# Gabor stage of a four-layer convolution kernel: rest tiles of two channel pairs mixed in one set of matmuls, passes and roots in another order

## What was changed

The third magnitude tile is no longer mixed in its own body. Matmuls of `py` for it are held back every second body, and there issued together for both channel pairs. For that the channels of odd pairs have their filters laid out with the two rows exchanged (`a ^ par`), so that an odd pair's rest tile adds to `py` quarters 0 and 1 where an even pair's adds to quarters 2 and 3. The magnitudes, the mix weights and the filters are kept for both parities, which doubles the small tensors `mhl`, `w1x`, `fwx` and the load of `fw`. In the last difference pass the direct pass is put in the middle, ahead of its last three products; ScalarE squares the `c` banks ahead of the last two banks, and the third tile's root is taken first. The PE loop runs from a pair's second half to the next one's first, with the first body ahead of it, and the loop over groups and that over pairs become one.

```diff
-X_RE, X_IM, Y_RE, C_HALF, Y_IM, C_ALL = range(1, MARKS + 1)
+X_RE, X_IM, Y_RE, C_HALF, C_ALL, Y_IM = range(1, MARKS + 1)
+ORDER = (2, 0, 1)
+MIX_MAIN = [[(par, t, 2 * (par ^ rest) + t, rest) for rest in range(2) for t in range(2)] for par in range(2)]
+MIX_REST = [(par, 2, 2 * (1 - par) + t, 2 + t) for par in range(2) for t in range(2)]
...
-        mhl = sb("mhl", [P, 2, TILES0, CHUNK], F16, s0)
+        mhl = sb("mhl", [P, 2, 2, TILES0, CHUNK], F16, s0)
...
             def squares(t):
...
+                act.wait_ge(conv_done, t * MARKS + (AHEAD + C_ALL))
+                nc.scalar.activation(sqr[:, 2, :], c_bank[0], ACT.Square).then_inc(c_read, 1)
+                nc.scalar.activation(sqi[:, 2, :], c_bank[1], ACT.Square).then_inc(square_done, 1)
                 act.wait_ge(conv_done, t * MARKS + (AHEAD + Y_IM))
                 nc.scalar.activation(sqi[:, 0, :], re_bank[1], ACT.Square).then_inc(square_done, 1)
                 nc.scalar.activation(sqi[:, 1, :], odd_bank[1], ACT.Square).then_inc(square_done, 1)
-                act.wait_ge(conv_done, t * MARKS + (AHEAD + C_ALL))
-                nc.scalar.activation(sqr[:, 2, :], c_bank[0], ACT.Square).then_inc(c_read, 1)
-                nc.scalar.activation(sqi[:, 2, :], c_bank[1], ACT.Square).then_inc(square_done, 1)
...
             def advance(t):
                 root_of(t, 0)
                 seed(t + 1, 0)
                 root_of(t, 1)
+                root_of(t, 2)
                 seed(t + 1, 1)
-                root_of(t, 2)
...
-            def mix():
-                for part in (((0, 0, 0), (1, 1, 0), (0, 2, 1), (1, 3, 1)), ((2, 2, 2), (2, 3, 3))):
+            def mix(par, joint):
+                for part in [MIX_MAIN[par]] + [MIX_REST] * joint:
                     for wt, h in PRODUCTS:
                         for half in range(2):
                             rows = slice(64 * half, 64 * half + 64)
-                            for tile, phase, unit in part:
+                            for of, tile, phase, unit in part:
                                 last = nc.tensor.matmul(py[32 * phase:32 * phase + 32, half, :],
-                                                        w1x[rows, wt, unit, :], mhl[rows, h, tile, :],
+                                                        w1x[rows, of, wt, unit, :], mhl[rows, of, h, tile, :],
                                                         start=False, stop=True, skip_group_check=True)
...
-                difference_pass(buf, 1)
+                difference_pass(buf, 1, (0, ))
                 pe.wait_ge(conv_done, t * MARKS + (AHEAD + C_HALF))
                 nc.tensor.sem_inc(passed, 1)
                 direct_pass(buf, 1)
+                difference_pass(buf, 1, (1, ))
                 pe.wait_ge(maghl_done, t + 1)
                 pe.wait_ge(w1x_ready, t + 1)
                 if buf == 1:
-                    pe.wait_ge(y_zero, g + 1)
+                    pe.wait_ge(y_zero, i + pair)
                 nc.tensor.sem_inc(passed, 1)
-                mix()
+                mix(1 - buf, buf == 0)
...
+            body(0, 0)
             for run, (g0, g1) in enumerate(CONV_RUNS):
-                with pe.Fori(g0, g1) as g:
-                    with pe.Fori(0, CQ // 2) as i:
-                        for buf in range(2):
-                            body(g, i, buf)
+                with pe.Fori(g0 * CQ // 2, g1 * CQ // 2 - 1) as i:
+                    body(i, 1)
+                    body(i, 2)
+                body(g1 * CQ // 2 - 1, 1)
```

More of the change, by code:

```diff
@@ L21 @@
+import itertools
 import math
@@ L144, in build @@
         mag = sb("mag", [P, TILES0, CHUNK], F32, s0)
-        mhl = sb("mhl", [P, 2, TILES0, CHUNK], F16, s0)
+        mhl = sb("mhl", [P, 2, 2, TILES0, CHUNK], F16, s0)
         patch = sb("patch", [P, 2, 3, TWIDE], F16, s0)
-        fws = sb("fws", [P, FSLOTS, C], F32, s0)
-        fwx = sb("fwx", [P, 2, WSLOTS, C], F16, s0)
+        fwx = sb("fwx", [P, 2, 2, WSLOTS, C], F16, s0)
         w1hl = sb("w1hl", [P, CQ, 2, UNITS * C], F16, s0)
-        w1x = sb("w1x", [P, 2, UNITS, C], F16, s0)
+        w1x = sb("w1x", [P, 2, 2, UNITS, C], F16, s0)
         s0.close()
@@ L213, in build @@
         py16 = py[:, :, :].bitcast(F16)
+        fws = sqr[:, :, :].rearrange("p t n -> p (t n)")[:, 0:2 * FSLOTS * C].rearrange("p (a g m) -> p a g m", a=2, m=C)
         re_bank = [pc[:, 0, :], pc[:, 1, :]]
@@ L399, in _ @@
             sp.dma_start(cst[:, :], const).then_inc(const_in, 16)
-            sp.dma_start(fws[:, :, :].rearrange("p g m -> p (g m)"), fw).then_inc(fw_in, 16)
+            sp.dma_start(fws.rearrange("p a g m -> p (a g m)"), fw).then_inc(fw_in, 16)
             sp.dma_start(wload[:, 0:CQ * UNITS * C], w1).then_inc(w1_in, 16)
@@ L454, in patches @@
                 sp.dma_start(patch[:, buf, 2, 0:LOAD], src).then_inc(x_in[buf], 16)
-                sp.wait_ge(conv_done, t * MARKS + (b * NQ * CQ * MARKS + C_ALL))
+                sp.wait_ge(conv_done, t * MARKS + (b * NQ * CQ * MARKS + Y_IM))
                 for img in range(2):
@@ L738, in seed @@
                 act.wait_ge(conv_done, t * MARKS + (AHEAD + X_RE + ri))
+                act.wait_ge(square_done, t * TILES0 + 2)
                 nc.scalar.activation(odd_bank[ri], re_bank[ri], ACT.Identity).then_inc(seeded, 1)
@@ L900, in _ @@
             ve.wait_ge(fw_in, 16)
-            nc.vector.tensor_reduce(fmax[:, :], fws[:, 0:4, 0:SO].rearrange("p g s -> p s g"), AX.X, ALU.max,
+            nc.vector.tensor_reduce(fmax[:, :], fws[:, 0, 0:4, 0:SO].rearrange("p g s -> p s g"), AX.X, ALU.max,
                                     apply_absolute_value=True).then_inc(fmax_ready, 1)
@@ L931, in _ @@
             for kind, i0, i1 in ((0, 0, 8), (1, 8, FSLOTS)):
-                last = nc.vector.tensor_tensor(fws[:, i0:i1, :], fws[:, i0:i1, :],
-                                               frec32[:, kind, :].unsqueeze(1).broadcast_to([P, i1 - i0, C]), ALU.mult)
+                last = nc.vector.tensor_tensor(
+                    fws[:, :, i0:i1, :], fws[:, :, i0:i1, :],
+                    frec32[:, kind, :].unsqueeze(1).unsqueeze(1).broadcast_to([P, 2, i1 - i0, C]), ALU.mult)
             link(last)
[L935 to L941, removed]
+            nc.vector.tensor_tensor(fws[:, :, 4:8, :], fws[:, :, 4:8, :], fws[:, :, 0:4, :], ALU.add)
+            link(nc.vector.tensor_tensor(fws[:, :, 8:12, :], fws[:, :, 8:12, :], fws[:, :, 12:16, :], ALU.add))
+            link(nc.vector.tensor_tensor(fws[:, :, 8:10, :], fws[:, :, 8:10, :], fws[:, :, 16:18, :], ALU.add))
+            nc.vector.tensor_copy(fwx[:, :, 0, 0:12, :], fws[:, :, 0:12, :])
+            link(nc.vector.tensor_copy(fwx[:, :, 0, 12:14, :], fws[:, :, 18:20, :]))
+            nc.vector.tensor_tensor(fwx[:, :, 1, 0:12, :], fws[:, :, 0:12, :], fwx[:, :, 0, 0:12, :], ALU.subtract)
+            nc.vector.tensor_tensor(fwx[:, :, 1, 12:14, :], fws[:, :, 18:20, :], fwx[:, :, 0, 12:14, :],
                                     ALU.subtract).then_inc(fw_split, 1)
@@ L963, in powers, with split @@
                 for i in range(TILES0):
-                    ve.wait_ge(square_done, t * TILES0 + (i + 2))
-                    nc.vector.tensor_tensor(sqr[:, i, :], sqr[:, i, :], sqi[:, i, :], ALU.add).then_inc(power_done, 1)
-            def split(t, i):
+                    ve.wait_ge(square_done, t * TILES0 + (i + 3))
+                    p = ORDER[i]
+                    nc.vector.tensor_tensor(sqr[:, p, :], sqr[:, p, :], sqi[:, p, :], ALU.add).then_inc(power_done, 1)
+            def split(t, i, par):
@@ L969, in split @@
                 done = t * TILES0 + (i + 1)
                 ve.wait_ge(mag_done, done)
-                nc.vector.tensor_copy(mhl[:, 0, i, :], mag[:, i, :]).then_inc(mag_hi, 1)
+                nc.vector.tensor_copy(mhl[:, par, 0, ORDER[i], :], mag[:, ORDER[i], :]).then_inc(mag_hi, 1)
                 ve.wait_ge(mag_hi, done)
-                ins = nc.vector.tensor_tensor(mhl[:, 1, i, :], mag[:, i, :], mhl[:, 0, i, :], ALU.subtract)
+                ins = nc.vector.tensor_tensor(mhl[:, par, 1, ORDER[i], :], mag[:, ORDER[i], :], mhl[:, par, 0, ORDER[i], :], ALU.subtract)
@@ L974, in split, with advance @@
                 if i == TILES0 - 1:
                     ins.then_inc(maghl_done, 1)
-            def advance(t, cp):
+            def advance(g, i, par):
+                t = g * CQ + i * 2 + par
                 powers(t)
                 ve.wait_ge(mixed, t + 1)
[L981 to L984, removed]
+                nc.vector.tensor_copy(w1x[:, par, :, :, :].rearrange("p h u m -> p (h u m)"),
+                                      w1hl[:, bass.ds(i * 2 + par, 1), :, :].rearrange("p o h n -> p (o h n)")
@@ L985, in advance, with advance_pairs @@
                                       ).then_inc(w1x_ready, 1)
+                for tile in range(TILES0):
+                    split(t, tile, par)
+            def advance_pairs(g, i0, i1, after=None):
+                with ve.Fori(i0, i1) as i:
```

(99 more changed lines are left out.)

2 lines of the change are left out of this document (1 added, 1 removed).

## The computation

```python
def _L0_conv_ref(x, filters, w1, b1):
    kern = filters.reshape(SO * 2, 1, K, K)          # 24 filters, real and imaginary, 15 x 15
    feat = conv_general_dilated(xr, kern, (1, 1), padding=[(7, 7), (7, 7)])   # each of 4*32 images alone
    feat = feat.reshape(Bb, C, SO, 2, Hh, Ww)
    mag = jnp.sqrt(feat[:, :, :, 0] ** 2 + feat[:, :, :, 1] ** 2)
    mag = jnp.swapaxes(mag, -1, -2).reshape(Bb, C * SO, Hh, Ww)
    y = jnp.einsum('oc,bchw->bohw', w1, mag) + b1[None, :, None, None]
    ...                                              # then normalised over each channel's image
```

## Where the time went without the edit

| | before |
|---|---|
| time, median of 3 runs | 2748.55 us (2745.79 to 2761.15) |
| the profiled execution | 2746.28 us, span 2744.3 us |
| PE busy | 2597.1 us (95%) |
| DVE busy | 1915.2 us (70%) |
| ACT busy | 1635.5 us (60%) |
| chain that ended last: PE | 86% |
| of it, the mix (L1404) | 12% |
| PE waits for the seed (L739), whole span | 14.8 us, 6 times |
| PE waits for `planes_d` patches, whole span | 6.0 us, 7 times |
| PE waits for `planes_x` patches, whole span | 4.8 us, 2 times |
| PE waits for the mix weights (L983), whole span | 7.8 us, 2 times |

### Its profile

The page is one execution under the profiler, slowest core; times in us unless marked ns, Lnnn a source line. Parts: engine busy times, 40 slices in busy tenths (PEclk is TensorE's granted clock), DMA queues, the critical chain, the costliest instruction groups (busy, mean ns, idle before and its releaser), DMA issues.

```text
span 2744.3 us, 165904 instructions
## 1 busy us (share of the span) xinstructions
PE 2597.1 (95%) x73582; PEld 1464.9 (53%) x73582; DVE 1915.2 (70%) x3518; ACT 1635.5 (60%) x2903; POOL 265.2 (10%) x188
## 2 busy tenths in 40 slices
PE   5989899999999999999999999999999799997959
PEld 3555465555555555555555555655555355543524
DVE  6667667766667676667676666767766776887874
ACT  3766567677777777777777777776767412120300
POOL 0100011200000000000000000001200041221020
PEclk9999999999999999999999999999999899999979
DMA  6999899988999999899999999987878120001304
GB/s 199 274 252 259 234 248 291 288 218 213 252 249 242 259 247 228 210 231 245 248 261 255 237 225 239 225 211 190 211 189 214 67 77 1 0 1 42 86 26 169
DMA packets 143765, 536.04 MB, mean 195 GB/s; under 512 B 16064, under 2 KB 16864, under 8 KB 142304
## 3 DMA queue, kind: packets, MB, share of 16 engines
q1 hardware_dynamic: 143712, 535.34, 74.6%
HBM read 467.50 MB, written 67.77 MB: 195 GB/s over the span
## 4 chain that ended last, share of the span: by engine, by line
PE 86%; DVE 7%; DMA 3%; issue 2%; ACT 1%; POOL 1%; SPq 1%; DVEq 0%; ACTq 0%
PE pc L1376 24%; PE pc L1361 20%; PE py L1404 12%; PE pn L1391 9%; PE pc L1471 8%; PE pw L1391 3%; PE pc L1554 3%; PE pc L1589 2%; DMA patch<-planes_d 2%; PE pn L1363 1%; PE pw L1363 1%; DMA X<-xt 1%; DVE X L1163 1%; DVE bst L852 1%; PE py L1471 1%
## 5 line engine op out<-in xcount | busy, mean ns | idle before, releaser
L1376 PE MATMUL pc<-patch,fwx 64*32 64x512 f16 x24576 | 789.9, 381 | 30.4 <-ACT pc L739 14.8
L965 DVE TENSOR_TENSOR sqr<-sqr,sqi 128x512 f32<-128x512 f32 x768 | 515.5, 702 | 416.8 <-ACT sqi L747 357.1
L1361 PE MATMUL pc<-patch,fwx 64*32 64x512 f16 x12288 | 728.2, 379 | 9.6 <-DMA patch<-planes_x 4.8
L1376 PEld LDWEIGHTS pc<-patch,fwx 64*32 64x32 f16 x24576 | 390.5, 92 | 330.5 <-issue 51.2
L973 DVE TENSOR_TENSOR mhl<-mag,mhl 128x512 f16<-128x512 f32 x768 | 534.9, 697 | 26.4
L1361 PEld LDWEIGHTS pc<-patch,fwx 64*32 64x32 f16 x12288 | 375.6, 91 | 308.9 <-issue 88.8
L756 ACT ACTIVATE mag<-sqr 128x512 f32<-128x512 f32 x768 | 484.0, 631 | 24.3 <-DVE sqr L965 23.9
L971 DVE CAST mhl<-mag 128x512 f16<-128x512 f32 x768 | 328.8, 428 | 193.9 <-ACT mag L756 190.9
L1391 PE MATMUL pw<-patch,fwx 64*32 64x512 f16 x6144 | 439.7, 383 | 2.0 <-issue 2.0
L1391 PE MATMUL pn<-patch,fwx 64*32 64x512 f16 x6144 | 440.2, 383 | 0.0
L739 ACT ACTIVATE pc<-pc 128x512 f32<-128x512 f32 x512 | 298.0, 582 | 233.2 <-PE pn L1363 185.0
(11 more groups left out here) (199 smaller groups left out, 2595.6 us busy)
## 6 DMA issues: line engine op xcount, KB each, us to landing
patch<-planes_d SPq DMA_DIRECT2D x512, 545.0 KB, 6.6
patch<-planes_x SPq DMA_DIRECT2D x256, 545.0 KB, 6.6
planes_d<-HL SPq DMA_DIRECT2D x12, 714.0 KB, 8.5
HL<-basis SPq DMA_DIRECT2D x32, 256.0 KB, 2.7
out<-X SPq DMA_DIRECT2D x32, 256.0 KB, 2.0
X<-xt SPq DMA_DIRECT2D x24, 256.0 KB, 11.3
wload<-ibasis SPq DMA_DIRECT2D x6, 1024.0 KB, 8.1
planes_d<-HL SPq DMA_DIRECT2D x16, 374.0 KB, 7.6
```

The source lines that it names most:

```text
L965: nc.vector.tensor_tensor(sqr[:, i, :], sqr[:, i, :], sqi[:, i, :], ALU.add).then_inc(power_done, 1)
L1361: nc.tensor.matmul(quadrant(re_bank[ri], half, img), fwx[rows, wt, 4 + 2 * kt + ri, :], moving, start=first, stop=kt == wt == 1)
L1376: last = nc.tensor.matmul(quadrant(bank, half, img), fwx[64 * t:64 * t + 64, wt, 2 * kt + ri, :], window(buf, img, t, half, h, 4 * kt + (0 ...
```

## A guess before measuring

The prediction took TensorE's matmul rounds to bound most of the first layer: 2748.5 us, less 85 for the joint mix, plus 3 for filter preparation and 5 for patch waits, gives 2672 us, with a range of 2655 to 2700 us.

## On the chip

The edit saved 1.1% of the run time.

The changed kernel takes 2718.03 us, median of 4 runs (2716.67 to 2724.01), against 2747.3 us for the kernel before beside it. The ratio is 0.9889, with a 95% interval of 0.9866 to 0.9911. That is 1.1% less, some 30 us, where 76 us were forecast; the time lies above the stated range.

A forecast was written before the change was run, and what follows sets the result against it.

The forecast's parts named there:

- TensorE alone sets the time in most bodies: Through most of the first layer TensorE is busy 199.64 of 200 us, and bodies follow each other every 7.95 us.
- a body would shorten by 0.33 us: First-layer bodies of 36 matmul rounds at 0.221 us lose three rounds in every two bodies, 85 us in all.
- all of this comes from the joint mix: Mixing third tiles together fills half-full rounds: 9 mix rounds in two bodies instead of 12, taking 85 us off.
- ScalarE and VectorE follow: In each body ScalarE's last squares come 0.35 us late, covered by a 0.71 us gap; VectorE, busy 139 of 200 us, fits.
- Some 5 us of new waits for patches: While planes are written, bodies 4% shorter ask the DMA engines for 262 GB/s, against 252 at share 0.98: 5 us lost.
- 3 us for the doubled filter preparation: At the kernel's start, preparing twice the filters costs about 3 us.
- The sum: Whole kernel: 2748.5 us less 85 for the joint mix, plus 3 for filters and 5 for patch waits, gives 2672 us.

## Looking back

### Why the prediction was wrong

**The main cause.** The forecast counted bodies and not code: it put the cost of the new loop layout at nothing, without a reason. The change lays the TensorE loops one body on, and so has 16 bodies of code instead of 8. Around the places where loops start and end, TensorE then stands still in the middle of its passes, up to 4.5 us at a time, for nothing that the profile names (such waits are called issue), and after some of these waits it works at a granted clock of 0.50 for some microseconds. That it waits for its own code is read from the queue named instruction, which carried 33 packets before, 51 after, and 33 again with the loops put back. With the loops laid as before and everything else changed, the kernel took 2688.8 us, inside the stated range, instead of 2718.0. So this layout costs 29 of the 46 us by which the forecast of 2672 us was missed. The same layout put alone into the kernel before cost 19 us (2771.5 against 2752.1). The waits named issue were 18.0 us before, 44.5 us after, and 18.4 us with the loops put back. The diff showed the doubled code, and the trace of the kernel before had issue waits of up to 3.1 us. The Trainium skill, "Runtime: NRT & Kernel Launch", section "Instruction fetch mechanics", says that an engine's instruction memory is refilled in blocks of 16 KiB by a DMA queue of its own. The trace agrees: 51 packets with 0.84 MB on the instruction queue, 16.5 KB each.

**That TensorE alone sets the time in most bodies, and that a body would shorten by 0.33 us: right.** A group of 16 bodies fell from 127.55 to 122.3 us, 5.25 us, where 16 x 0.33 = 5.3 was forecast. This held for the eight of 16 groups that nothing else disturbed.

**That all of this comes from the joint mix: wrong in the split.** The forecast took a half-full round of matmuls (four of them, on half of the array's eighths) as dear as a full round of eight, 0.221 us, so that mixing two third tiles together would save three rounds in two bodies. In the kernel before that came out, with 7.95 us for 36 rounds. With the third tiles mixed apart again but all else changed, a group took 125.7 us and the kernel 2753.1 us, 35 us more. So the joint mix gives 3.4 us of the 5.25 a group, and two rounds in two bodies instead of three. The single loop gives 0.35 us. The other 1.5 us come with the rest of the change: the exchanged rows of odd pairs, which put their half-full rounds on the other two quarters of `py`, and the new order of passes and squares. No run had one of these alone. In that kernel the next pass overlaps with the half-full rounds in every second body, so the right total of 5.25 us owes something to luck: steps that the forecast did not have made up for the round that the joint mix did not save. The Trainium skill, "TensorEngine Tiling (Array Packing)", section "Key Properties", says that tiles of the array work independently; the trace agrees, as in that kernel a pass began at 1009.20 us before the mix's last matmuls at 1009.54.

**That ScalarE and VectorE follow: right in the bodies, not everywhere.** TensorE's waits for the seed (ScalarE's copy ahead of a difference pass) went from 14.8 to 17.4 us in all. In the short body the seed starts with no idle time ahead of it, so there is hardly room for more. But the mix waited 11.5 us for the magnitudes split by VectorE, where it had waited 7.8 us for its weights before; one of these waits, in group 3, is 5.4 us long where it was 3.4 us.

**Some 5 us of new waits for patches: wrong on the place and on the cost.** TensorE's waits for patches rose from 10.8 to 16.2 us; that this is 5.4 us is luck, as most of it came elsewhere. The forecast looked for them where planes are written. From 700 to 900 us, from which it was worked out, the DMA engines gave 264 GB/s without a wait; in the first two groups, where planes are also written, the waits for `planes_d` patches rose from 6.0 to 9.4 us and those for `planes_x` patches fell from 4.8 to 2.6 us. The rest came in group 12, where no planes are written but 256 KB of `xn` are loaded in each body: 232 to 234 GB/s at a full share, patches landing after 10.0 us, bodies of 8.3 us. That group took 130.0 us instead of 122.3, so it alone lost 7.7 us, 4.1 us of it in waits named after patches. With those loads spread over two groups it took 122.3 us.

**3 us for the doubled filter preparation: wrong, it cost nothing.** TensorE cleared its banks 1.0 us later (27.19 instead of 26.16 us), but it then waits for the first patches in both kernels, and its first pass began at 31.22 us, where it was 31.59 us before. The second body's first square began at 48.96 us, and at 49.06 us before.

**The sum.** From the second body to the last, in the profiled executions, 83 us were to be won and 27 us were. Of the 56 us lost, 29 return with the loops put back, and in the kernel with the loops so laid 7 us lie in group 12. The other 20 us lie mostly in groups 0, 1, 14 and 3: there that kernel is 7.6, 5.5, 4.0 and 2.6 us above the length before less 5.25 us. In the first two groups its waits for the seed are 17.8 us where they were 12.8 us, and in group 3 it waits 5.3 us for the split magnitudes; no run took these apart, and their cause stays open.

### What to carry to other kernels

When a diff peels or unrolls a loop on the engine that sets the time, count its instructions as code as well as work: look for waits named issue and for the instruction queue's packets in the profile before, and expect a new stretch of straight code beside a loop to cost what those waits cost, and now and then a slow clock after them. Before booking a gain of some per cent in every body, find the stretches in which the DMA engines are already near a full share, since there the gain may not be had; the share alone does not decide it, as from 700 to 900 us it reached 1.00 without a wait. A matmul round that is half full may cost less than a full one, if the work behind it starts on the part of the array that it leaves free; so price it in the new order and not only in the old.

### What the runs showed of the hardware that was not expected

- A stream of matmuls seems to outrun the loading of its own code. A matmul of 64 by 32 with its weight load goes by in 0.22 / 8 = 0.028 us, and in straight code of this kind TensorE stood still for up to 4.5 us at a time. Inside a loop of two bodies no such wait appears (from 700 to 900 us TensorE was busy 200.00 of 200 us).
- After such a wait of 2.83 us the granted clock was 0.50 for 5 us (the 1.2 GHz level), and a round took 0.42 us instead of 0.22. After one of 2.98 us, 11 us later, it stayed at 1.00 (the 2.4 GHz level).
- The rate at which the DMA engines are full depends on what they move: 264 GB/s with patches and planes together passed without a wait, while patches with `xn` stopped at 232 to 234 GB/s. The kernel before had moved 237 to 242 GB/s in that same stretch at the same share of 1.03 to 1.04, without a wait; why the rate then fell with waits was not tried.
